# The last batch's scores one ahead, and the first batch's maxima in two bank pairs

## The diff under test

In the head, the first norm's turn (`norm_T`, `norm_low`, and the second batch's statistics) stands ahead of the keys; the product of bv and Wo goes to bank 7 and ahead of the second turn; Wo's parts are made behind the sixth maximum of body 0; the maxima of body 0 alternate between banks 0, 1 and banks 2, 3. In body 16 the scores are issued one step ahead and alternate between banks 2, 3 and banks 0, 1; the residual's addition on GpSimd comes first; the last two late weight parts, the first gathered tile's turn and its high part move; the second norm's turn of batch 14 leaves the body. Behind it the rest of batches 14 and 15 is interleaved in another order with the first tile's hidden matmuls, and VectorE makes the second tile's low part ahead of the statistics and the second half of the hidden parts.

```diff
@@ -363,6 +363,18 @@
...
             return maxima, ahead, turns, attention, post, weights, splits, judged
+        def score_bank(m, v):
+
+            return 2 if not isinstance(m, int) or m < NB or v % 2 == 0 else 0
+
+        def out_bank(n, c):
+
+            return 5 + c if not isinstance(n, int) or n < NB - 1 or c == 0 else 3
+
+        def max_bank(n, w):
+
+            return 2 if isinstance(n, int) and n == 0 and w % 2 else 0
+
         def lists_at(m, par, first):
@@ -737,10 +749,13 @@
...
                     send_entry(t - 3, n)
+                last = isinstance(m, int) and m == NB
+                if last:
+                    residual(m - 2)
                 if sending:
...
                     paced(here[1], 2)
-                if post:
+                if post and not last:
                     residual(m - 2)
...
@@ -907,16 +922,16 @@
...
             ins.then_inc(bvcol_ready, 1)
+            norm_T(0)
             k_high(0, 5)
-            norm_T(0)
+            q_high(0, 6)
             context_high(1, 0, 1)
-            q_high(0, 6)
             norm_T(1)
...
                 maxima, ahead, turns, attention, post, weights, splits, judged = parts_of(m)
-                late_at_step = {NB - 1: {0: 0, 1: 1, 3: 2, 4: 3, 6: 4, 7: 5}, NB: {0: 6, 1: 7}}.get(m, {}) if isinstance(m, int) else {}
+                late_at_step = {NB - 1: {0: 0, 1: 1, 3: 2, 4: 3, 6: 4, 7: 5}, NB: {1: 6, 3: 7}}.get(m, {}) if isinstance(m, int) else {}
                 def high(w):
...
@@ -929,7 +944,7 @@
...
                     nc.scalar.activation(probs[v % 2][:].rearrange("p h t -> p (h t)"),
-                                         banks[:, 2:4, :].rearrange("p b t -> p (b t)"),
+                                         banks[:, score_bank(m, v):score_bank(m, v) + 2, :].rearrange("p b t -> p (b t)"),
                                          ACT.Exp, scale=float(DH) ** -0.5 / QSCALE / QSCALE).then_inc(exp_done, 1)
...
@@ -966,20 +981,20 @@
...
                             values(m, par)
+                        if isinstance(m, int) and m == NB:
+                            high_x(0, 0)
                     elif v == 6:
...
                     elif v == 7:
-                        if isinstance(m, int) and m == NB:
-                            high_x(0, 0)
-                        if post:
+                        if post and not (isinstance(m, int) and m == NB):
                             norm2_T(m - 2)
...
                     copy_out(3)
-                if lists_at(m, par, LEAD):
+                if lists_at(m, par, LEAD) and within(m, 0, NB - 1):
                     spread(t - 2)
...
@@ -1015,10 +1030,13 @@
...
             relu(0, e, 0)
+            relu(0, e, 1)
+            norm2_T(NB - 2)
             attended_T(NB - 1)
-            for b in range(1, 4):
-                relu(0, e, b)
+            relu(0, e, 2)
             high_x(1, 1)
+            relu(0, e, 3)
+            spread(NB // 2 - 2)
             tiles(act, step, 0)
@@ -1086,7 +1104,7 @@
...
                 dve.wait_ge(tok_done, 2 * n + c + 1)
-                rows = bank(5 + c).rearrange("p (h w) -> p h w", w=32)
+                rows = bank(out_bank(n, c)).rearrange("p (h w) -> p h w", w=32)
                 link(nc.vector.reciprocal(recip[c][:].unsqueeze(2), rows[:, :, DH:DH + 1]))
...
@@ -1117,7 +1135,7 @@
...
                 nc.vector.tensor_reduce(negmax[:, c, 8 * (g // 2):8 * (g // 2) + 8].rearrange("p (m g p2) -> p m g p2", m=2, g=2)[:, :, g % 2, :],
-                                        banks[:, 0:2, :].rearrange("p m (p2 k) -> p m p2 k", k=L),
+                                        banks[:, max_bank(n, w):max_bank(n, w) + 2, :].rearrange("p m (p2 k) -> p m p2 k", k=L),
                                         AX.X, ALU.max, negate=True).then_inc(mx_red, 1)
...
@@ -1136,25 +1154,26 @@
...
             dve.wait_ge(biases_ready, 1)
+            norm1_stats(1, 0, 1)
+            norm_low(0)
             k_low(0, 5)
-            norm_low(0)
-            norm1_stats(1, 0, 1)
             q_low(0, 6)
             context_low(1, 1)
+            norm_low(1)
             split_whole(wv, xres, wv_full, wv_high, wv_split)
-            norm_low(1)
-
-            dve.wait_ge(consts, 16 * N_CONST)
-            dve.wait_ge(bvwo_done, 1)
-            dve.wait_ge(tanh_ready, 34)
-            link(nc.vector.tensor_tensor(out_bias[:], banks[:, 6, 0:D], bo_b[:], ALU.add))
-            nc.vector.tensor_scalar(out_bias[:], out_bias[:], tanh_x[:], None, ALU.mult).then_inc(obias_ready, 1)
-            whole_wo = [a.rearrange("p m n -> p (m n)") for a in (wo[:, 0], wo[:, 1])]
-            link(nc.vector.tensor_scalar(tanh_o[:], tanh_x[:], 1.0 / QSCALE, None, ALU.mult))
-            nc.vector.tensor_scalar(whole_wo[0], x2T[:].rearrange("p m t -> p (m t)"), QSCALE, None, ALU.mult).then_inc(wo_high, 1)
-            dve.wait_ge(wo_high, 1)
-            nc.vector.scalar_tensor_tensor(out=whole_wo[1], in0=x2T[:].rearrange("p m t -> p (m t)"), scalar=QSCALE, in1=whole_wo[0],
-                                           op0=ALU.mult, op1=ALU.subtract).then_inc(wo_split, 1)
+
+            def output_weights():
+                dve.wait_ge(consts, 16 * N_CONST)
+                dve.wait_ge(bvwo_done, 1)
+                dve.wait_ge(tanh_ready, 34)
+                link(nc.vector.tensor_tensor(out_bias[:], banks[:, 7, 0:D], bo_b[:], ALU.add))
+                nc.vector.tensor_scalar(out_bias[:], out_bias[:], tanh_x[:], None, ALU.mult).then_inc(obias_ready, 1)
+                whole_wo = [a.rearrange("p m n -> p (m n)") for a in (wo[:, 0], wo[:, 1])]
+                link(nc.vector.tensor_scalar(tanh_o[:], tanh_x[:], 1.0 / QSCALE, None, ALU.mult))
+                nc.vector.tensor_scalar(whole_wo[0], x2T[:].rearrange("p m t -> p (m t)"), QSCALE, None, ALU.mult).then_inc(wo_high, 1)
+                dve.wait_ge(wo_high, 1)
+                nc.vector.scalar_tensor_tensor(out=whole_wo[1], in0=x2T[:].rearrange("p m t -> p (m t)"), scalar=QSCALE, in1=whole_wo[0],
+                                               op0=ALU.mult, op1=ALU.subtract).then_inc(wo_split, 1)
             def low(w, t, par):
...
@@ -1349,7 +1368,7 @@
...
                 maxima, ahead, turns, attention, post, weights, splits, judged = parts_of(m)
-                late_at_step = {NB - 1: {1: 0, 2: 1, 4: 2, 5: 3, 7: 4}, NB: {0: 5, 1: 6, 2: 7}}.get(m, {}) if isinstance(m, int) else {}
+                late_at_step = {NB - 1: {1: 0, 2: 1, 4: 2, 5: 3, 7: 4}, NB: {1: 5, 2: 6, 4: 7}}.get(m, {}) if isinstance(m, int) else {}
                 listing, gating, q = lists_at(m, par, LEAD), lists_at(m, par, LEAD + 1), t - 2
...
@@ -1422,6 +1441,8 @@
...
                             low(1, t, par)
+                    if w == 5 and isinstance(m, int) and m == 0:
+                        output_weights()
                     if w in late_at_step:
...
@@ -1476,13 +1497,13 @@
...
             attended(n, 1)
-            router(n - 1, 0, 7)
             attended_low(n)
             cut_hidden(0, 0, 0)
+            router(n - 1, 0, 7)
             residual(n)
+            low_x(1, 1)
             norm2_stats(n)
             cut_hidden(0, 0, 1)
-            low_x(1, 1)
             def entries(q):
...
@@ -1607,7 +1628,6 @@
...
                     pe.wait_ge(wv_split, 1)
-                    pe.wait_ge(wo_split, 1)
                 for c in range(C):
...
@@ -1622,10 +1642,10 @@
...
                     pe.wait_ge(qs_full[w // 4], 32 * (n + 1))
-                wait(pe, mx_red, 8 * n + w)
+                wait(pe, mx_red, 8 * n + w if not isinstance(n, int) or n else w - 1)
                 for j in (0, 2, 1, 3):
                     r, i = HALF_ROWS * (j // 2), 2 * g + j % 2
-                    ins = nc.tensor.matmul(banks[:, j // 2, (j % 2) * L:(j % 2 + 1) * L],
+                    ins = nc.tensor.matmul(banks[:, max_bank(n, w) + j // 2, (j % 2) * L:(j % 2 + 1) * L],
                                            qs[par][r:r + KR, i, c * P:(c + 1) * P], ks[par][r:r + KR, i, :], start=True, stop=True)
...
@@ -1643,10 +1663,17 @@
...
                     pe.wait_ge(row_full[v_ // 4], 32 * (n + 1))
-                wait(pe, exp_done, 8 * n + v_)
+                if v_ == 0 and isinstance(n, int) and n == 0:
+                    pe.wait_ge(mx_red, 8)
+                if not isinstance(n, int) or n < NB - 1 or v_ == 0:
+                    wait(pe, exp_done, 8 * n + v_)
+                elif v_ == 1:
+                    pe.wait_ge(mx_red, 8 * NB)
+                else:
+                    pe.wait_ge(exp_done, 8 * n + v_ - 1)
                 for j in (0, 2, 1, 3):
                     r, i = HALF_ROWS * (j // 2), 2 * g + j % 2
-                    ins = nc.tensor.matmul(banks[:, 2 + j // 2, (j % 2) * L:(j % 2 + 1) * L],
+                    ins = nc.tensor.matmul(banks[:, score_bank(n + 1, v_) + j // 2, (j % 2) * L:(j % 2 + 1) * L],
```

(39 more changed lines are left out.)

## The computation

```python
def xattn(queries, keys, values):            # keys = values = context
    q = (queries @ Wq + bq), k = (keys @ Wk + bk), v = (values @ Wv + bv)   # split in 16 heads
    attn = softmax(q @ k.T / sqrt(16))
    return (attn @ v) @ Wo + bo
def ffn(x):
    logits = x @ Wr + br
    gate = softmax(the 2 largest of logits, -inf elsewhere)
    h = relu(einsum('td,edh->teh', x, W1) + b1)
    y = einsum('teh,ehd->ted', h, W2) + b2
    return einsum('ted,te->td', y, gate)
x = x + tanh(g_xattn[0]) * xattn(layernorm(x), ctx_1024, ctx_1024)
x = x + tanh(g_ffn[0]) * ffn(layernorm(x))
```

## The kernel as it stood

| | |
|---|---|
| time, median of 3 runs | 836.75 us (835.48 to 837.84) |
| the profiled execution's own time, its span | 833.6 us, 831.8 us |
| busy over the span: TensorE, VectorE, ScalarE, GpSimd | 87%, 73%, 49%, 55% |
| TensorE busy, 20 to 30 us, 30 to 45 us | 6.34 of 10 us, 11.87 of 15 us |
| TensorE busy, 378 to 386 us, 400 to 416 us, 416 to 430 us | 7.55 of 8 us, 14.13 of 16 us, 9.35 of 14 us |
| granted TensorE clock, 10 to 20 us, 30 to 45 us | 0.98, 0.50 |
| granted TensorE clock, 378 to 386 us, 400 to 416 us | 0.57, 0.72 |

### Its profile

The page is one execution under the profiler, slowest core; times in us unless marked ns, Lnnn a source line. Parts: engine busy times, 40 slices in busy tenths (PEclk is TensorE's granted clock), DMA queues, the critical chain, the costliest instruction groups (busy, mean ns, idle before and its releaser), DMA issues.

```text
span 831.8 us, 21356 instructions
## 1 busy us (share of the span) xinstructions
PE 726.9 (87%) x6536; PEld 488.2 (59%) x6537; DVE 609.4 (73%) x1256; ACT 406.4 (49%) x783; POOL 458.8 (55%) x453
## 2 busy tenths in 40 slices
PE   2679999888888888877879999999999999999982
PEld 2335555454555544433657777777777777777761
DVE  5668888889898889996356787667666666676653
ACT  2256777677776767675333333333333333333330
POOL 6224444566565676437447677755655555556522
PEclk9689999999999999997689999999999999999997
DMA  6436656676767665553312232343232222333321
GB/s 188 121 85 207 187 162 183 164 191 173 187 154 172 185 183 162 155 141 114 69 49 46 40 52 46 52 54 52 46 48 46 44 48 46 50 50 49 44 32 20
DMA packets 96790, 85.32 MB, mean 103 GB/s; under 512 B 22257, under 2 KB 86001, under 8 KB 96593
## 3 DMA queue, kind: packets, MB, share of 16 engines
q1 hardware_dynamic: 80752, 65.73, 29.1%
q0 software_dynamic: 15680, 18.69, 14.2%
q10 hardware_dynamic: 288, 0.00, 0.0%
HBM read 53.61 MB, written 30.62 MB: 101 GB/s over the span
## 4 chain that ended last, share of the span: by engine, by line
PE 41%; DVE 19%; issue 16%; DMA 9%; POOL 8%; ACT 4%; POOLq 1%; DVEq 0%; ACTq 0%; SPq 0%
PE banks L1765 10%; DMA out_dram<-yb,dest_idx 7%; DVE negmax L1119 7%; PE banks L1661 5%; POOL xg L704 4%; PE banks L1747 4%; PE banks L1749 4%; PE banks L1748 4%; PE banks L1577 3%; ACT probs L931 2%; PE banks L1649 2%; PE banks L1563 2%; POOL out_dram L778 2%; DVE stats L1043 2%; PE banks L1702 2%
## 5 line engine op out<-in xcount | busy, mean ns | idle before, releaser
L994 ACT ACTIVATE hid<-banks,b_col 128x256 f32<-128x256 f32 (+1 forms) x312 | 124.2, 452 | 219.3 <-PE banks L1749 112.9
L1765 PE MATMUL banks<-wall,hh 128*128 x568 | 204.8, 380 | 1.4 <-DVE hl L1458 1.0
L778 POOL DMA_INDIRECT out_dram<-yb,dest_idx x71 | 124.8, 1757 | 126.8 <-DMA out_dram<-yb,dest_idx 58.5
L1119 DVE TENSOR_REDUCE negmax<-banks 128x4 f32<-128x1024 f32 x128 | 155.7, 1217 | 20.7 <-PE banks L1628 20.0
L1747 PE MATMUL banks<-xh,wall 128*128 128x256 f16 (+1 forms) x624 | 163.2, 266 | 5.2 <-ACT hid L994 4.3
L931 ACT ACTIVATE probs<-banks 128x1024 f32<-128x1024 f32 x128 | 131.1, 1024 | 71.8 <-PE banks L1649 70.8
L1749 PE MATMUL banks<-xh,wall 128*128 128x256 f16 (+1 forms) x624 | 163.2, 266 | 0.0
L1748 PE MATMUL banks<-xl,wall 128*128 128x256 f16 (+1 forms) x624 | 163.2, 266 | 0.0
L1765 PE MATMUL banks<-wall,hl 128*128 x568 | 144.3, 273 | 0.0
L1661 PE MATMUL banks<-probs,vaug 128*32 128x256 f32 x1024 | 84.4, 402 | 26.1 <-ACT probs L931 15.3
L689 POOL DMA_INDIRECT token_lists<-entry,place_i x64 | 69.2, 1082 | 66.4 <-ACT probs L931 41.9
(11 more groups left out here) (203 smaller groups left out, 1177.6 us busy)
## 6 DMA issues: line engine op xcount, KB each, us to landing
raw<-in_L_ffn_W SPq DMA_DIRECT2D x16, 512.0 KB, 5.7
wst<-in_L_ffn_W SPq DMA_DIRECT2D x16, 512.0 KB, 6.4
k_parts<-kparts SPq DMA_DIRECT2D x48, 128.0 KB, 5.5
q_parts<-qparts SPq DMA_DIRECT2D x48, 128.0 KB
ks<-k_parts SPq DMA_DIRECT2D x64, 96.0 KB, 2.3
qs<-q_parts SPq DMA_DIRECT2D x64, 96.0 KB, 2.2
xin<-in_x SPq DMA_DIRECT2D x16, 256.0 KB, 2.9
cin<-in_ctx SPq DMA_DIRECT2D x16, 256.0 KB, 3.3
```

What stands on the lines that cost most here:

```text
L778: nc.gpsimd.indirect_dma_start(out_rows, bass.IndirectOffsetOnAxis(dest_idx[par][:, s:s + 1], 0), yb[par][:, s, :], None, compute_op=ALU.a ...
L994: ins = nc.scalar.activation(hid[half][:, c % (HC // 2), 0:subs(j) * P], banks[:, b, c % 2 * TS:c % 2 * TS + subs(j) * P], ACT.Relu, bias= ...
L1119: nc.vector.tensor_reduce(negmax[:, c, 8 * (g // 2):8 * (g // 2) + 8].rearrange("p (m g p2) -> p m g p2", m=2, g=2)[:, :, g % 2, :], banks ...
L1765: ins = nc.tensor.matmul(dst, h_[:, c, s * P:(s + 1) * P], w_, start=(c == 0 and k == 0), stop=(c == HC - 1 and k == 1))
```

## Measured

New time over old: 0.9848, so faster.

The changed kernel took 824.27 us (median, 823.19 to 824.68) beside 837.07 us of the kernel before on the same chip: ratio 0.9848, 95% interval 0.983 to 0.9865, so 12.7 us faster (1.52% of 837.07; 11.3 to 14.2). Timed again later on another chip it took 826.03 us beside 836.06 us, ratio 0.9876 (0.9845 to 0.9907), 10.4 us. The forecast was 829 us, 825 to 834: the direction was right, the gain was larger than the forecast 8 us, and the first measurement lies just under the range (the second lies inside it).

A forecast was written before the change was run, and what follows sets the result against it. The prediction took only two short stretches to change, the first batch's maxima and the attention-to-expert seam, with the engines elsewhere working as before. Head 2.5 + scores ahead 4.5 + low part 1 = 8 us, giving 829 us, range 825 to 834.

The forecast's parts named there:

- the second tile's low part: After the seam: TensorE idles 3.18 us for this part, made behind VectorE's hidden parts; making it ahead of them gains 1 us.
- Scores one ahead: Seam, last batch's attention: issuing scores one ahead wins most of TensorE's 5.4 us idle from 386 to 400 us; 4.5 us.
- Head: First batch's maxima: two bank pairs let VectorE run almost without gaps, ending near 38.5 us, not 41.8; 2.5 us gained.
- The 0.8 us deducted for lagging row transfers: Head: the gain was counted as 2.5 us, not 3.3, as the row transfers may lag.
- What is won stays won: Between and behind the two changed stretches the engines work as before, so the gain there should last to the end.
- The way to the slower side: Later keys and last batch's output behind hidden matmuls delay transfers, residual and lists beyond the gain: 840 us; slower by over 0.3%: 0.04.

## Review

### Why the prediction was wrong in size

**Main cause of the outcome.** The kernel became 10.4 to 12.7 us faster because TensorE waits less at two places, the first batch's maxima and above all the seam between attention and experts. From the first exponential of body 16 (the last batch's attention) to the low part of the third expert tile's hidden values, the seam took 65.1 us and takes 56.3, and 57.1 in a second trace. In it TensorE's idle time fell from 12.2 us to 7.0 and 8.9 us, and its busy time from 52.9 us to 49.4 and 48.3 us, as the mean granted clock rose from 0.80 to 0.85 and 0.86. A kernel that has of the whole change only the last batch's scores one ahead and the second tile's operands early has that stretch at 56.4 us and is 10.1 us faster than before (7.1 to 13.2), so these two account for the seam's gain. With the head's edits alone taken back the kernel was still 7.9 us faster than before (5.4 to 10.4).

**Step that failed: the second tile's low part, sized at 1 us.** This is the low float16 part of the second expert tile's inputs, which VectorE makes. The prediction saw that TensorE idled 3.18 us for it and that it would now be made ahead of VectorE's hidden parts, but counted 1 us, with no reason for leaving the other 2.2 out. Moving that one instruction back behind the statistics and the hidden parts took the changed kernel from 824.27 and 826.03 us (ratios 0.9848 and 0.9876) to 831.10 us (ratio 0.9948): it is worth 6 to 8 us by the ratios. The other way round it is 6.6 us: the kernel before with the last batch's scores one ahead had ratio 0.9958, and with the second tile's operands early as well 0.9879. Two things were missed. The wait vanished whole: in the changed kernel TensorE has no idle time of note ahead of the second tile, and with the move taken back it has 3.62 us. And in two traces TensorE ran at a lower clock behind the wait: the second tile's first hidden chunks ran 5.2 us at a mean granted clock of 0.68 in the kernel before (6.0 us at 0.55 with the move taken back), and run 3.5 us at 1.00, all of it at the higher of the two levels (2.4 GHz). Wait and clock are 3.2 + 1.7 = 4.9 us by the trace of the kernel before, 3.6 + 2.5 = 6.1 us by that with the move taken back. The seam as a whole differs by 4.5 and 3.7 us between that trace and the two of the changed kernel, as its earlier part ran faster there (mean clock 0.90 from body 16's first exponential to the first tile's hidden low part, against 0.80 and 0.78). The other 2 to 4 us of the timed difference no trace shows, so why the line is worth that much stays open in part.

The Trainium skill, TensorE: Matmul & The Clock Gate, section "HAM oscillation — how this bites in real kernels", says that a wait between groups of matmuls can put the array back to its lower clock, so that the next group starts slow, and advises an order that keeps it busy. The two traces above agree (0.68 and 0.55 behind idle stretches of 3.18 and 3.62 us). One differs: with only the scores one ahead, the chunks behind an idle stretch of 3.19 us ran at 1.00. So a wait of this length may or may not cost the clock.

**Scores one ahead, 4.5 us: mechanism right, size somewhat large.** ScalarE's wait for scores in body 16, 8.7 us in the kernel before, is gone in the first trace of the changed kernel and 0.8 us in the second; other waits of ScalarE have taken a part of it. Alone on the kernel before this gave 3.5 us (1.8 to 5.3), and taking it back from the changed kernel cost 1.1 to 3.4 us. In the traces it takes 7.3 us off the seam when alone (65.1 to 57.8), of which 3 us are clock and not scores (1.7 us behind the low part's wait, 1.4 us in the seam's last piece); taken back from the whole it costs 0 to 2.2 us up to the second tile's hidden low part.

**Head, 2.5 us: right in mechanism and about right in size.** It was forecast that the keys would start 2.3 us later at no cost, that the trip of keys and queries through memory would set the first maxima, and that the reductions would then run almost without gaps to 38.5 us. The keys start at 11.81 us (2.3 later), TensorE waits 2.79 us for the query rows, and the last reduction ends at 38.08 us for 41.8. Batch 3's exponentials begin 2.1 to 3.5 us earlier than in the kernel before, and taking the head back cost 2.5 to 4.8 us. The 0.8 us deducted for lagging row transfers were not needed in the first trace. In the second the first reduction came 1.0 us later and the last ended at 39.79 us, so there the deduction was rather too small.

**"What is won stays won": held.** The first two traces seemed to deny it, since body 16 began 1.2 us later in the changed kernel although batch 3 was 3.5 us ahead. The middle, from batch 3's first exponential to body 16's, took 275.9 to 278.3 us in seven other traces with the same instructions there, against 273.6 in that one trace of before, an execution that lay 3.5 us under its median. One of the seven is a kernel that equals the kernel before up to that point, at 276.3 us. So the difference is most likely that execution's own.

**The way to the slower side did not come.** The keys' later start cost next to nothing (the first reduction starts at 24.33 and 25.32 us in the two traces, 24.94 before), and moving the last batch's output behind the first hidden matmuls did not hold the lists back: the stretch behind the seam took 387.5 us before and 386.2 us after.

### What to carry to other kernels

Where two pipelines meet, list for the first work of the second one what it waits for, and put that small instruction ahead of the large ones that have a later reader: one line was worth 6 to 8 us here. Price such a wait of TensorE in full when the reason for it is removed, and as an upper end add the work behind it at the lower clock, which two of three traces here had. Compare two traces by stages with marks in both, and check a stage that the change doesn't touch before believing a difference of a few microseconds.

### What the runs showed of the hardware

The same instructions took different times from one execution to the next: the kernel before ranged from 831.23 to 837.52 us over 21 runs on one chip. TensorE's clock goes with a part of it: the loop step between the second and the third tile took 14.5 us at a mean granted clock of 1.00 (two traces), 15.8 to 16.2 us at 0.89 (five) and 17.4 us at 0.80 (one). Elsewhere the clock alone does not explain it. From body 15's first exponential to body 16's, before (first row: its trace) took 25.3 us at a mean clock of 0.91, and every other trace 26.8 to 27.1 us, that with the scores ahead alone (second row, identical up to there) at 0.85, but the first trace of the changed kernel at 0.75, in the same 27.1 us:

```profile
353.90:379.20 25.30, 18.47 (x182) 9.52 (x181) 22.09 (x48) 17.06 (x27) 11.02 (x11) 0.91 0.59 162
```

```profile
354.50:381.60 27.10, 20.09 (x186) 10.09 (x184) 23.82 (x48) 17.21 (x26) 10.98 (x11) 0.85 0.49 139
```

The clock also fell without a long idle stretch. In the first trace of the changed kernel TensorE was busy 7.61 of 10 us from 387 to 397 us at 0.97, none of its waits in the seam was longer than 1.4 us, and the next 4 us had 0.61:

```profile
397.00:401.00 4.00, 2.84 (x14) 2.16 (x15) 0.73 (x2) 0.21 (x1) 3.51 (x4) 0.61 0.17 24
```

In the three kernels that keep the wait ahead of the second tile, the traced execution is 3.1 to 3.5 us under the median of its runs (833.6 and 837.07, 827.7 and 830.97, 828.01 and 831.10); in the other five timings it lies between 1.5 us under and 0.4 us over it (the changed kernel: 824.68 and 824.55 us). Whether untraced executions of those three lose still more clock behind the wait stays open: it would account for the timed value of the low part, but no trace shows it.
